# Score and value products split in halves around other TensorE work, in a new order of a layer stack's parts

## The diff under test

`scores` and `attend` take a half as argument: the first half waits for the inputs and the PSUM tile, the second signals. Between the halves of a tile TensorE runs one other part (a projection or a transpose). The lists of all engines have a new order, some parts run for a unit one step younger (`hidden`, `gate` and `gelu` of the feed-forward part, `scores` and `mask_add` of tile 0, one `out_proj`, `turn` of k1), and the lists of PSUM users and the weight reloads follow. The work itself is the same. ScalarE and GpSimd, cut here, are reordered in the same manner.

```diff
-        TB = [("ev_k1", 2), ("evP0", 2), ("evP1", 2), ("ev_q0", 1), ("ev_q1", 1), ("ev_k0", 1)]
-        SB = [("msk0", 2), ("msk1", 2), ("evO0", 2), ("evO1", 2)]
-        F6 = [("res", 3), ("add2", 4), ("gat1", 3)]
-        F7 = [("gat0", 4), ("gat2", 4), ("cen", 3), ("fsd", 3), ("norm", 3)]
+        TB = [("evP0", 2), ("evP1", 2), ("ev_q0", 1), ("ev_q1", 1), ("ev_k0", 1), ("ev_k1", 1)]
+        SB = [("msk1", 2), ("evO0", 2), ("evO1", 2), ("msk0", 1)]
+        F6 = [("add2", 4), ("gat1", 3), ("res", 2)]
+        F7 = [("cen", 3), ("fsd", 3), ("norm", 3), ("gat0", 3), ("gat2", 3)]
...
-            def scores(u, t):
+            def scores(u, t, half):
-                pe.wait_ge(S[f"ev_q{t}"], u.n + 1)
-                pe.wait_ge(S[f"ev_k{t}"], u.n + 1)
-                vacated(pe, u, SB, f"msk{t}")
-                for c in range(PAIRS):
+                if half == 0:
+                    pe.wait_ge(S[f"ev_q{t}"], u.n + 1)
+                    pe.wait_ge(S[f"ev_k{t}"], u.n + 1)
+                    vacated(pe, u, SB, f"msk{t}")
+                for c in range(4 * half, 4 * half + 4):
...
-                i.then_inc(S["sc"], 1)
+                if half:
+                    i.then_inc(S["sc"], 1)
... # TensorE's list (attend is split in the same way)
-                run(scores, 2, 0)
-                run(hidden, 4, 0)
-                run(turn, 2, "k1")
-                run(project, 1, "k1")
-                run(hidden, 4, 2)
-                run(scores, 2, 1)
-                run(out_proj, 3, 0, True)
-                run(out_proj, 3, 1, False)
-                run(project, 1, "v0")
-                run(down, 4)
-                run(project, 1, "v1")
-                run(mean, 3)
-                run(turn_p, 2, 0)
-                run(project, 0, "q0")
-                run(turn_p, 2, 1)
-                run(attend, 2, 0)
-                run(turn, 1, "q0")
-                run(variance, 3)
-                run(project, 0, "q1")
-                run(spread, 3)
-                run(turn, 1, "q1")
-                run(attend, 2, 1)
-                run(turn, 1, "k0")
-                run(project, 0, "k0")
-                run(hidden, 3, 1)
+                run(scores, 2, 1, 0)
+                run(project, 1, "k1")
+                run(scores, 2, 1, 1)
+                run(out_proj, 3, 0, False)
+                run(down, 4)
+                run(mean, 3)
+                run(project, 1, "v0")
+                run(turn_p, 2, 0)
+                run(variance, 3)
+                run(project, 1, "v1")
+                run(spread, 3)
+                run(turn_p, 2, 1)
+                run(project, 0, "q0")
+                run(turn, 1, "q0")
+                run(hidden, 3, 0)
+                run(attend, 2, 0, 0)
+                run(turn, 1, "q1")
+                run(attend, 2, 0, 1)
+                run(project, 0, "q1")
+                run(attend, 2, 1, 0)
+                run(turn, 1, "k0")
+                run(attend, 2, 1, 1)
+                run(hidden, 3, 2)
+                run(hidden, 3, 1)
+                run(scores, 1, 0, 0)
+                run(project, 0, "k0")
+                run(scores, 1, 0, 1)
+                run(turn, 1, "k1")
+                run(out_proj, 2, 1, True)
... # VectorE's list, after the change (the order before is in the code above)
+                run(sine, 1, "k0")
+                run(mask_add, 2, 1)
+                run(row_max, 2, 1)
+                run(row_sum, 2, 0)
+                run(residual, 3)
+                run(cosine, 1, "k1")
+                run(row_inv, 2, 0)
+                run(sine, 1, "k1")
+                run(norm_max, 1, "q")
+                run(centre, 3)
...
+                run(norm2, 0, "q1")
+                run(gate, 3, 1)
+                run(mask_add, 1, 0)
+                run(gate, 3, 2)
+                run(row_max, 1, 0)
+                run(cosine, 0, "k0")
```

More of the change, by code:

```diff
@@ L455, in step @@
                 reload(st, 0, next_part, "k")
-                reload(st, 3, next_w1)
                 reload(st, 2, next_wo)
@@ L460, in step @@
                 run(values, 1)
+                reload(st, 2, next_w1)
                 ahead(st, 3, next_fv)
@@ L694, in turn_p, with attend @@
                 i.then_inc(S["trP"], 1)
[L696 to L702, removed]
+            def attend(u, t, half):
+                if half == 0:
+                    pe.wait_ge(S[f"evP{t}"], u.n + 1)
+                    if t == 0:
+                        pe.wait_ge(S[f"v_in{u.slot}"], 256 * u.twos + 256)
+                    vacated(pe, u, SB, f"evO{t}")
+                for c in range(2 * half, 2 * half + 2):
                     for w in range(4):
@@ L711, in attend @@
                                               skip_group_check=True)
-                i.then_inc(S["pv"], 1)
+                if half:
+                    i.then_inc(S["pv"], 1)
             def out_proj(u, t, first):
@@ L751, in hidden @@
                 pe.wait_ge(S["aff"], u.n + 1)
-                if j == 1 and u.b == 0:
+                if j == 0 and u.b == 0:
                     pe.wait_ge(S["w1_in"], 16 * u.layer + 16)
@@ L1124, in run @@
                         part(u, *args)
-                run(cosine, 1, "k0")
                 run(sine, 1, "k0")
[L1128 to L1131, removed]
+                run(mask_add, 2, 1)
+                run(row_max, 2, 1)
+                run(row_sum, 2, 0)
+                run(residual, 3)
                 run(cosine, 1, "k1")
-                run(mask_add, 2, 1)
+                run(row_inv, 2, 0)
                 run(sine, 1, "k1")
[L1135 to L1139, removed]
+                run(norm_max, 1, "q")
+                run(centre, 3)
+                run(row_sum, 2, 1)
                 run(add_down, 4)
-                run(row_sum, 2, 1)
                 run(row_inv, 2, 1)
-                run(centre, 3)
                 run(norm_inv, 1, "q")
+                run(rstd, 3)
                 run(norm2, 1, "k0")
+                run(normal, 3)
                 run(norm2, 1, "k1")
@@ L1151, in step @@
                 run(norm2, 0, "q0")
-                run(rstd, 3)
-                run(normal, 3)
+                run(gate, 3, 0)
                 run(cosine, 0, "q1")
@@ L1156, in step @@
                 run(norm2, 0, "q1")
-                run(norm_max, 0, "q")
+                run(gate, 3, 1)
[3 more added lines that the diff above has]
+                run(cosine, 0, "k0")
             dve.wait_ge(S["pads"], 68)
@@ L1362, in f_square @@
                 if u.earlier(1):
-                    act.wait_ge(S["hid2"], u.n)
+                    act.wait_ge(S["hid1"], u.n)
                 nc.scalar.activation(fq, fc, ACT.Square).then_inc(S["fsq"], 1)
@@ L1410, in step @@
                 reload(st, 0, "q")
-                run(gelu, 4, 1)
-                run(gelu, 4, 0)
-                run(turned, 2, "k1")
+                run(x_high, 0)
+                run(exps, 2, 0)
                 run(square, 1, "k1")
-                run(x_high, 0)
-                run(gelu, 4, 2)
+                run(f_shift, 3)
+                run(exps, 2, 1)
                 run(norm_sqrt, 1, "q")
-                run(exps, 2, 0)
+                run(f_square, 3)
                 reload(st, 0, "k")
                 run(v_out, 1, 0)
-                run(exps, 2, 1)
-                run(f_shift, 3)
+                run(f_sqrt, 3)
+                run(p_out, 2, 0)
                 run(v_out, 1, 1)
-                run(f_square, 3)
-                run(p_out, 2, 0)
+                run(p_out, 2, 1)
+                run(affine, 3)
                 run(square, 0, "q0")
-                run(p_out, 2, 1)
+                run(turned, 1, "q0")
+                run(norm_sqrt, 1, "k")
+                run(gelu, 3, 0)
+                run(o_out, 2, 0)
                 reload(st, 0, "v")
[L1429 to L1432, removed]
+                run(turned, 1, "q1")
                 run(square, 0, "q1")
-                run(turned, 1, "q1")
-                run(affine, 3)
                 run(o_out, 2, 1)
                 run(turned, 1, "k0")
+                run(gelu, 3, 2)
+                run(gelu, 3, 1)
                 run(square, 0, "k0")
+                run(turned, 1, "k1")
             for l in range(LAYERS):
@@ L1534, in step @@
                 run(add, 1, "k0")
-                run(less_max, 2, 0)
+                run(less_max, 2, 1)
+                run(p_norm, 2, 0)
                 run(x_low, 0)
-                run(less_max, 2, 1)
+                run(p_norm, 2, 1)
                 reload(st, 0, split_part, "k", w_next)
-                run(p_norm, 2, 0)
-                run(p_norm, 2, 1)
                 run(scale, 1, "q0")
@@ L1543, in step @@
                 run(add, 1, "k1")
+                run(scale, 1, "k0")
                 reload(st, 0, split_part, "v", w_next)
-                run(scale, 1, "k0")
+                run(scale, 1, "k1")
                 run(add, 0, "q0")
```

(2 more changed lines are left out.)

## The program it belongs to

```python
def attn_layer(x, Wqkv, qs, ksc, Wo):                  # 16 heads of 64, windows of 32 tokens
    q, k, v = (sh(t) for t in jnp.split(x @ Wqkv, 3, -1))
    q = l2norm(q) * qs
    k = l2norm(k) * ksc
    ...                                                # rotary: cos and sin products of q and k
    out = local_attention(q, k, v)                     # own window and the one before, softmax
    return out.transpose(0, 2, 1, 3).reshape(b, n, INNER) @ Wo
def ffn_layer(x, g, bln, W1, b1, W2, b2):
    xn = (x - mu) / jnp.sqrt(var + 1e-05) * g + bln
    a, gate = jnp.split(xn @ W1 + b1, 2, -1)
    return a * jax.nn.gelu(gate, approximate=False) @ W2 + b2
for i in range(DEPTH):                                 # DEPTH = 6
    x = attn_layer(shift_tokens(x), ...) + x
    x = ffn_layer(shift_tokens(x), ...) + x
```

## Where the time went without the edit

| quantity | before |
|---|---|
| median of 3 runs | 2141.07 us (2140.65 to 2147.79) |
| profiled execution, its own time | 2138.37 us |
| its span | 2136.3 us |
| busy share PE / VectorE / ScalarE / GpSimd | 86% / 72% / 70% / 64% |
| chain that ended last: PE / issue / ACT / DVE / POOL | 74% / 10% / 6% / 6% / 2% |
| mean granted TensorE clock | 0.924 of full speed |

### Profiler output for the unedited kernel

The page is one execution under the profiler, slowest core; times in us unless marked ns, Lnnn a source line. Parts: engine busy times, 40 slices in busy tenths (PEclk is TensorE's granted clock), DMA queues, the critical chain, the costliest instruction groups (busy, mean ns, idle before and its releaser), DMA issues.

```text
span 2136.3 us, 77002 instructions
## 1 busy us (share of the span) xinstructions
PE 1831.9 (86%) x33532; PEld 1522.3 (71%) x33532; DVE 1533.2 (72%) x2331; ACT 1489.7 (70%) x1895; POOL 1368.6 (64%) x681
## 2 busy tenths in 40 slices
PE   6688874799888989899898889888989898898987
PEld 5455553677777777777777778777878777777775
DVE  3688854777677767777777777776777777687762
ACT  2799963577676767767676767777767677677763
POOL 1355424676777676777667776767776677667661
PEclk8899996899999989999999999998999999899997
DMA  3000001131323231323223232314132222323130
GB/s 113 35 1 1 2 1 42 41 80 43 82 59 86 55 75 41 92 53 78 63 53 73 59 86 55 76 40 105 40 92 49 62 73 65 70 53 73 42 86 9
DMA packets 70572, 123.06 MB, mean 58 GB/s; under 512 B 15902, under 2 KB 17950, under 8 KB 69854
## 3 DMA queue, kind: packets, MB, share of 16 engines
q1 hardware_dynamic: 70238, 118.14, 22.8%
HBM read 21.09 MB, written 2.62 MB: 11 GB/s over the span
## 4 chain that ended last, share of the span: by engine, by line
PE 74%; issue 10%; ACT 6%; DVE 6%; POOL 2%; DMA 0%; DVEq 0%; SPq 0%; ACTq 0%; POOLq 0%
PE ps L669 10%; PE ps L709 9%; PE ps L722 8%; PE ps L657 8%; PE ps L661 7%; PE ps L658 7%; PE ps L683 6%; PE ps L759 6%; PE ps L693 4%; DVE arena L1020 3%; PE ps L771 3%; PE ps L745 2%; PE ps L730 1%; ACT arena L1192 1%; ACT arena L1199 1%
## 5 line engine op out<-in xcount | busy, mean ns | idle before, releaser
L1495 POOL TENSOR_TENSOR arena<-arena 128x1024 f32<-128x1024 f32 x192 | 455.6, 2373 | 179.6 <-DVE arena L1020 179.6
L1008 DVE TENSOR_TENSOR arena<-ps,tab 128x1024 f32<-128x1024 f32 x192 | 235.0, 1224 | 261.3 <-PE ps L669 194.8
L1502 POOL TENSOR_TENSOR arena<-arena 128x1024 f32<-128x1024 f32 x192 | 363.6, 1904 | 83.8 <-DVE arena L1045 83.8
L657 PE MATMUL ps<-w_hi,x_hi 128*128 128x512 f32 x576 | 271.5, 471 | 131.5 <-DVE arena L1020 120.2
L1300 ACT ACTIVATE arena<-ps 128x1024 f32<-128x1024 f32 x192 | 196.6, 1024 | 242.7 <-PE ps L661 242.7
L1508 POOL TENSOR_TENSOR arena<-arena 128x1024 f32<-128x1024 f32 x96 | 182.8, 1904 | 180.1 <-DVE arena L1059 180.1
L1326 ACT ACTIVATE arena<-ps 128x1024 f32<-128x1024 f32 x192 | 196.7, 1025 | 75.7 <-PE ps L669 75.7
L658 PE MATMUL ps<-w_lo,x_hi 128*128 128x512 f32 x576 | 243.9, 423 | 0.0
L669 PE MATMUL ps<-consts,arena 128*128 128x128 f32 x1536 | 232.1, 300 | 5.9 <-issue 4.7
L657 PEld LDWEIGHTS ps<-w_hi,x_hi 128*128 128x128 f32 x576 | 116.1, 202 | 165.6 <-DVE arena L1020 98.8
L1020 DVE TENSOR_TENSOR arena<-ps,tab 128x1024 f32<-128x1024 f32 x192 | 233.0, 1214 | 0.0
(11 more groups left out here) (133 smaller groups left out, 3680.4 us busy)
## 6 DMA issues: line engine op xcount, KB each, us to landing
arena<-arena SPq DMA_DIRECT2D x672, 128.0 KB, 2.4
arena<-arena SPq DMA_DIRECT2D x96, 64.0 KB, 2.4
arena<-w_qk SPq DMA_DIRECT2D x10, 512.0 KB, 3.8
arena<-w_att SPq DMA_DIRECT2D x6, 512.0 KB, 3.6
wo<-w_att SPq DMA_DIRECT2D x24, 128.0 KB, 3.0
w<-w_ffn SPq DMA_DIRECT2D x6, 341.0 KB, 3.8
tables<-arena SPq DMA_DIRECT2D x1, 1536.0 KB, 5.1
tab<-tables SPq DMA_DIRECT2D x6, 256.0 KB, 2.9
```

Of the source, the lines that this page charges most:

```text
L657: pe.matmul(p_ps[:, 512 * c:512 * c + 512], hi, w_hi[:, w], start=True, stop=False)
L1008: nc.vector.tensor_tensor(rotated[f].rearrange("p (h d) -> p h d", d=DH), p_ps.rearrange("p (h d) -> p h d", d=DH), rep(tab[u.layer % 2][: ...
L1495: nc.gpsimd.tensor_tensor(rotated[f], rotated[f], sines[int(f[1])], ALU.add).then_inc(S["add_" + f], 1)
L1502: nc.gpsimd.tensor_tensor(r, r, rep(ninv[f], 2, DH), ALU.mult).then_inc(S["scl_" + f], 1)
```

## A guess before measuring

It took TensorE to bound the layer stack, busy 355 of 400 us. A step of 36.6 us loses 3.4 and gains 4.3, some 0.9 us more, 45 us over about 50 steps: 2185 us, 8 times in 10 between 2070 and 2250.

## Measured

Change in run time: +2.8%.

| quantity | after |
|---|---|
| median of 4 runs | 2203.07 us (2198.54 to 2205.1), before 2141.04 us (4 runs) |
| ratio to the kernel before | 1.0279, 95% interval 1.0252 to 1.0307 |
| profiled execution, its own time and span | 2205.07 us, 2203.3 us |
| mean granted TensorE clock | 0.942, before 0.924 |

The kernel became 62 us slower. In the traces the first variance product of the stack starts at 431.38 us before and 432.02 us after, the 46th at 2070.49 and 2130.72 us. That is 36.42 and 37.75 us a step over 45 steps, 60 us in all, so the loss lies in the repeated step.

What follows compares the result with a forecast made beforehand.

Steps and rivals of the forecast that it cites:

- The old gaps close: TensorE's wait before the second q projection (2.15 us) and issue gaps (1.29 us) can go, up to 3.4 us a step.
- New waits behind VectorE: TensorE waits at k1, v0, v1, the scores and attend: about 6 us a step, 4.3 after hiding.
- The sum: Per step 36.6 - 3.4 + 4.3 us, some 0.9 us more; over about 50 steps 45 us.
- something that hides waits: TensorE's clock: some of the about 6 us of new waits a step hides its slow stretches, leaving 4.3.
- spread the small instructions: Halves break up TensorE's runs of 256 small instructions, so their 1.29 us a step of issue gaps can go.
- the new order of VectorE's list: Mask additions and reductions delay k0 and k1 readout: about 6 us against 4 of other TensorE work before k1.

## Afterwards

### Why the prediction was right in its time and wrong about the part at fault

The forecast was 2185 us, slower, between 2070 and 2250 us; the kernel took 2203.07 us, 2.8% more than before.

- *The old gaps close.* The prediction put 2.15 us a step on the wait before the second q projection and 1.29 us on issue gaps inside the runs of small matmuls, 3.4 us in all. The first went, the second fell to 0.55 us. Right in kind, 0.55 us too generous.
- *New waits behind VectorE.* About 6 us a step was forecast, 4.3 after hiding: 1.7 us before the k1 projection, 2.5 at the mean product and v0, 1.3 and some tenths at v1 (behind ScalarE's copy of v0) and at the scores and value products. Measured were 1.56 us before k1 and 2.14 us, but at the down product ahead of the mean: it uses the PSUM tile that the residual must first have read. The wait at v1 was 0.7 us in 42 steps, practically nothing. So 3.7 us of new waits, 0.6 less than forecast: one where it was forecast, one a product earlier than forecast, and the third not there.
- *The sum.* Gaps of 3.45 us a step before became 1.56 + 2.14 + 0.55 = 4.25 us, which gives 0.8 us a step, near the 0.9 forecast. That the two agree so well is luck: the gain and the new waits were each put about 0.6 us too high, and the two errors cancel. The step grew by 1.33 us (36.42 to 37.75). The other 0.5 us is TensorE's own work, for which the prediction had no term. The down product runs behind its wait at 512 ns a matmul on average and not 378, six matmuls, 0.8 us a step. The score and value products, in halves, were busy for 3.50 and 4.60 us a step and not 3.10 and 4.31. Other matmuls made up for some of it, as the transposes with 278 ns each and not 299, while the granted clock was 0.97 and not 0.94 (500 to 1950 us). In the prediction's sum the clock stood only as something that hides waits.
- *The cause.* Here a step of the prediction failed. It booked the halves as a gain alone (they "spread the small instructions") and put the loss on the new order of VectorE's list. It left out that a product that signals after its second half signals later by the projection between the halves. With the new order and all products whole the kernel took 2045.14 us (ratio 0.9572); with the old order and products in halves around small parts (a hidden product or a transpose), 2057.91 us (0.9638). Each part alone is a gain.

The main cause of the measured outcome: in the new order each score product has a whole projection, some 1.6 us of TensorE work, between its halves, and signals only after the second. The mask addition at the head of VectorE's work waits for that signal, and behind it in the same in-order list stand a row maximum and the cosine and sine of k0 for tile 0 (which the k1 projection waits for), and a row maximum, a row sum and the residual for tile 1 (which the down product waits for). So the projection was put into the one chain that sets the step, twice. With both score products made whole ahead of the projections, the value products still in halves and everything else as changed, the kernel took 2072.82 us and no longer 2203: VectorE stood still 1.2 us before a mask addition on average, where it had been 2.5 us, and from tile 0's scores to the down product it took 12.9 and not 15.2 us on average (11.26 and 14.88 us in steps without a long issue gap). With tile 0's alone made whole it took 2143.93 us, so both tiles have their share.

That the VectorE list closes this chain was shown separately: with the row maximum of tile 0 moved behind the sine of k0, and the halves left where they were, the kernel took 2149.71 us, 53 us less, against a forecast of 2150. So the list is a necessary part, as the prediction had it. But the same list does no harm when the score signal comes early.

Three things stay open. Halves around a short part were tried in the old order alone; that in the new order too the filler's length does the harm, and not the split as such, is argued from it. With the residual ahead of the row maximum and row sum the kernel took 2242.13 us: its own wait was cured and a larger one, 4.1 us a step before the projections, came in its place; that was read from the waits and not followed further. And the value products in halves cost 1.4% in the new order, though their issue gaps shrank from 19.8 us to 4.5 us. The traces explain a part of that (TensorE needed 7.90 us and not 7.34 for the stretch with these products, which ate up what the gaps gave back), but no run was made for it.

### What to carry to other kernels

When a group of small instructions is split to let other work in between, ask who waits for its last signal and put only short work between the halves if that wait is on the chain that closes the step; otherwise the filler's time is added there (here a projection of 1.6 us, twice a step). In a software pipeline with in-order lists, an instruction that stands idle holds back everything behind it, so look up the idle time before the first reader of a signal (here the mask addition: 22.8 us in 1450 us before, 189.8 us after), not only TensorE's own gaps. And test the parts of a change apart: here each of the two alone gained about 4%, and both together cost 2.8%.

### What the runs showed of the hardware that was not expected

The gaps that the profile calls issue look like waits for TensorE's own instructions. Of the 42 such gaps of at least 0.8 us before matmuls of the kernel before, from 500 to 1950 us, 39 end within 0.4 us after a packet of the instruction queue has landed (16,384 bytes each; the two clocks of the trace aligned by one offset, chosen for the best match; at other offsets 6% match on average). After the change only 10 such gaps are left, and all of them match at their best offset; with the new order and whole products it is 37 of 38. The best offset is the same in the three traces, to 0.1 us. That is a coincidence in time that was counted, not an experiment. The Trainium skill (Runtime: NRT & Kernel Launch, "Instruction fetch mechanics") says that instructions come in blocks of 16 KiB, 256 instructions, fetched ahead in sequence, and that the cost of crossing a block is mostly hidden. The packet size agrees. If these gaps are the fetch, it was not hidden in runs of 256 small instructions without a pause: 53.0 us in 1500.
